# Gate and up products of an expert FFN with the weight blocks as stationary operand and the tile's rows moving

## The chip, the cores and the metric

The kernel runs on one core of a Trainium2 chip (trn2). The metric is the device time of one execution in microseconds. The time before is the median of three runs, 701.98 us (700.47 to 702.91). Engines are named as in the profile: PE is TensorE's matmuls, PEld its weight loads, DVE is VectorE, ACT is ScalarE, POOL is GpSimd, SP the engine that issues most DMAs. An engine name with a q behind it is that engine's sequencer.

## The reference

Four blocks follow each other, each added to x (8 x 112 tokens of 256 values): a one-head cross attention, an expert FFN, a 16-head cross attention, and a second expert FFN. The change lies in the two expert FFNs. Cut to that part:

```python
# layer 0: 8 experts, inner size 1024, top 2 by a Sinkhorn plan pi
g = jnp.einsum('nd,efd->enf', xf, W_gate)
u = jnp.einsum('nd,efd->enf', xf, W_up)
y = jnp.einsum('enf,edf->end', jax.nn.silu(g) * u, W_down)
for k in range(TOP_K):
    out = out + y[top_idx[:, k], n_ar] * pi[:, k:k + 1]
# layer 1: 8 experts, inner size 512, top 2 by softmax; the same form
h = jnp.einsum('td,eid->tei', x, w1)
y = h[..., INTER:] * jax.nn.silu(h[..., :INTER])
out = jnp.einsum('tei,ehi,te->th', y, w2, combine)
```

## The kernel before

Each engine has its own program, written out by hand, and the engines meet at semaphores. The order of the work is the order in which the code stands; there is no scheduler.

For an FFN, `routing` finds each token's two experts and sorts the token copies into TILES = 21 slot tiles of 128 rows, so that all rows of a tile belong to one expert. GpSimd gathers the rows (L506), TensorE turns them (L698) and they are kept in float16 as a high and a low part, `xThi` and `xTlo`, in the tile `region`: for each slot tile two blocks of 128 inner values by 128 rows. The weights come by DMA in chunks of one expert and 256 inner values (`stage`), times 256, and are split in the same way into `whi` (ScalarE, L913) and `wlo` (VectorE, L1149). A product of two such pairs takes three float16 matmuls: high by high, high by low, low by high.

A layer runs in phases of FC = 256 inner values: 4 phases in layer 0 and 2 in layer 1. Each phase goes over all 21 tiles, so there are 6 x 21 = 126 passes of a tile. All three engines walk it with one function, `pipeline`, which for s = 0 to 22 calls A(s), X(s + 2), Bf(s - 1), Cf(s - 2), and an extra step that splits a piece of the next phase's weights on ScalarE and VectorE. On TensorE these are:

- A, `gate_up` (L726): for tile s, 6 matmuls of 512 columns into bank s % 2. The stationary operand is a block of the tile's rows, the moving one is 256 gate and 256 up weights. The bank then holds 128 rows by 512 inner values.
- X, `turn_x` (L698), in the first phase of a layer only: two transposes for the tile two ahead.
- Bf, `turn_h` (L737): two float32 transposes of the product `hh`, into bank 2 or 3.
- Cf, `down` (L749): 6 matmuls of 256 columns with the turned product as stationary operand.

Between them ScalarE takes SiLU of the gate half into `sg` (`silu`, L1027), VectorE multiplies by the up half into `hh` (`product`, L1348), ScalarE copies the turned product as its high part `hThi` (`hT_high`, L1034), VectorE makes the low part `hTlo` (`hT_low`, L1354), and after the down product VectorE adds to `yacc` (`add`, L1362), or ScalarE writes it in the first phase.

The expert of a tile is known only at run time.
Of the kernel before, what the change touches and what calls it, by code (L numbers as in the profile page):

```python
# [104 lines left out]
def build(nc, a):  # L105
    ctx = ExitStack()
    with ctx:
# [5 lines left out]
        def S(name):  # L113
            if name not in sems:
                sems[name] = ctx.enter_context(nc.semaphore(name))
            return sems[name]
# [400 lines left out]
        def pipeline(A, X, Bf, Cf, extra=None):  # L517

            for s in range(TILES + 2):
                if s < TILES:  # L520
                    A(s, s % 2)
                if s + 2 < TILES:
                    X(s + 2)
                if 0 <= s - 1 < TILES:
                    Bf(s - 1, (s - 1) % 2)
                if s >= 2:
                    Cf(s - 2, s % 2)
                if extra is not None and s - 1 in EXTRA:
                    n = EXTRA.index(s - 1)
                    extra(n // 4, n // 2 % 2, n % 2)  # L530

        @block.tensor
        def _(pe):
# [153 lines left out]
            def experts(lay):  # L687

                pe.wait_ge(S("te_ready"), lay + 1)
                for s in range(TILES):  # L690
                    pe.reg_load(expert_at[s], te[0:1, s:s + 1])  # L691
                def turn_x(s):
                    g0 = lay * TILES + s
                    pe.wait_ge(S(f"rows{s}"), 16 * (lay + 1))
                    if s >= 2:
                        pe.wait_ge(S("xT_sb"), g0 - 1)
                    for k in range(KD):
                        last = pe.transpose(pb[6 + s % 2][:, k * 128:(k + 1) * 128],  # L698
                                            yacc[:, s, k * 128:(k + 1) * 128], ident[:])
                    last.then_inc(S("rows_turned"), 1)  # L700

                if lay == 0:
                    pe.wait_ge(S("vs_sb"), 2 * B)
                    pe.wait_ge(S("kl_sb"), 2 * B)
                turn_x(0)
                turn_x(1)

                for p in range(PHASES[lay]):
                    ph = sum(PHASES[:lay]) + p
                    G = ph * TILES  # L710
                    w = ph % 2
                    pe.wait_ge(S("w_lo"), (ph + 1) * E * 2)
                    pe.wait_ge(S("w_hi"), (ph + 1) * E * 2)

                    def gate_up(s, par):
                        off = pe.snap(expert_at[s], min_val=0, max_val=(E - 1) * EW)  # L716
                        if p == 0:
                            pe.wait_ge(S("xT_sb"), lay * TILES + s + 1)
                        if s >= 2:
                            pe.wait_ge(S("h_ready"), s + (G - 1))  # L720
                        elif G:
                            pe.wait_ge(S("h_ready"), G)
                        n = 0
                        for k in range(KD):
                            for st, mvg in ((xThi, whi), (xThi, wlo), (xTlo, whi)):
                                last = pe.matmul(pb[par][:, :], st[:, s, k, :], mvg[:, w, ds(off + k * 2 * FC, 2 * FC)],  # L726
                                                 start=(n == 0), stop=(n == 3 * KD - 1))
                                n += 1
                        last.then_inc(S("gu_ps"), 1)

                    def turn_h(s, par):
                        pe.wait_ge(S("h_ready"), s + (G + 1))

                        if G or s >= 2:
                            pe.wait_ge(S("hT_lo"), s + (G - 1))
                        for k in range(FC // 128):
                            last = pe.transpose(pb[2 + par][:, k * 128:(k + 1) * 128],  # L737
                                                hh[:, par, k * 128:(k + 1) * 128], ident[:])
                        last.then_inc(S("hT_ps"), 1)

                    def down(s, par):
                        off = pe.snap(expert_at[s], min_val=0, max_val=(E - 1) * EW)  # L742
                        pe.wait_ge(S("hT_lo"), s + (G + 1))
                        if G or s >= 2:
                            pe.wait_ge(S("y_acc"), s + (G - 1))
                        n = 0
                        for k in range(FC // 128):
                            for st, mvg in ((hThi, whi), (hThi, wlo), (hTlo, whi)):
                                last = pe.matmul(pb[4 + par][:, 0:D], st[:, par, k, :],  # L749
                                                 mvg[:, w, ds(off + KD * 2 * FC + k * D, D)],  # L750
                                                 start=(n == 0), stop=(n == 3 * (FC // 128) - 1))
                                n += 1
                        last.then_inc(S("y_ps"), 1)

                    pipeline(gate_up, turn_x if p == 0 else lambda s: None, turn_h, down)

            pe.wait_ge(S("attn1_in"), 16 * 9)
            pe.wait_ge(S("la_ready"), B)
# [140 lines left out]
        def _(act):  # L899
# [109 lines left out]
            def experts(lay):  # L1009
                def x_high(s):  # L1010
                    act.wait_ge(S("rows_turned"), lay * TILES + s + 1)
                    nc.scalar.copy(xThi[:, s, :, :].rearrange("p k n -> p (k n)"), pb[6 + s % 2][:, 0:KD * 128]
                                   ).then_inc(S("xT_hi"), 1)

                x_high(0)
                x_high(1)
                for p in range(PHASES[lay]):
                    ph = sum(PHASES[:lay]) + p
                    G = ph * TILES

                    def silu(s, par):
                        act.wait_ge(S("gu_ps"), s + (G + 1))
                        if s >= 2:
                            act.wait_ge(S("h_ready"), s + (G - 1))
                        elif G:
                            act.wait_ge(S("h_ready"), G)
                        nc.scalar.activation(sg[:, par, :], pb[par][:, 0:FC], ACT.Silu, scale=1.0 / WSCALE  # L1027
                                             ).then_inc(S("silu_ready"), 1)

                    def hT_high(s, par):  # L1030
                        act.wait_ge(S("hT_ps"), s + (G + 1))
                        if G or s >= 2:
                            act.wait_ge(S("y_ps"), s + (G - 1))
                        nc.scalar.copy(hThi[:, par, :, :].rearrange("p k n -> p (k n)"), pb[2 + par][:, 0:FC]  # L1034
                                       ).then_inc(S("hT_hi"), 1)

                    def split(i, v, half):
                        w_hi(((ph + 1) % 2, i * 2 + v), v, i + (ph + 1) * (E // 2), half)

                    def first_sum(s, par):  # L1040
                        act.wait_ge(S("y_ps"), s + (G + 1))
                        nc.scalar.mul(yacc[:, s, :], pb[4 + par][:, 0:D], 1.0 / WSCALE).then_inc(S("y_acc"), 1)

                    pipeline(silu, lambda s: None if p else x_high(s), hT_high,
                             lambda s, par: None if p else first_sum(s, par), split if ph + 1 < NPH else None)
# [51 lines left out]
        def _(dve):  # L1097
# [230 lines left out]
            def experts(lay):  # L1328
# [9 lines left out]
                for p in range(PHASES[lay]):  # L1338
# [3 lines left out]
                    def product(s, par):  # L1342
                        dve.wait_ge(S("silu_ready"), s + (G + 1))
                        if s >= 2:
                            dve.wait_ge(S("hT_ps"), s + (G - 1))
                        elif G:
                            dve.wait_ge(S("hT_ps"), G)
                        nc.vector.scalar_tensor_tensor(hh[:, par, :], pb[par][:, FC:2 * FC], 1.0 / WSCALE,  # L1348
                                                       sg[:, par, :], ALU.mult, ALU.mult
                                                       ).then_inc(S("h_ready"), 1)  # L1350

                    def hT_low(s, par):
                        dve.wait_ge(S("hT_hi"), s + (G + 1))
                        nc.vector.tensor_tensor(hTlo[:, par, :, :].rearrange("p k n -> p (k n)"),  # L1354
                                                pb[2 + par][:, 0:FC],
                                                hThi[:, par, :, :].rearrange("p k n -> p (k n)"), ALU.subtract
                                                ).then_inc(S("hT_lo"), 1)

# [206 lines left out]
```

## Time and profile before

| | us |
|---|---|
| median of three runs | 701.98 |
| the profiled execution | 705.11 |
| its span | 703.4 |
| TensorE busy, matmuls | 555.7 |
| TensorE busy, weight loads | 388.3 |
| VectorE busy | 446.8 |
| ScalarE busy | 306.6 |
| GpSimd busy | 146.8 |

The span is the time from the first to the last instruction of the profiled execution; 1.7 us lie around it. Busy times of the engines overlap. A matmul's duration includes the way through the array, so matmuls that follow each other overlap too, and their pace is read from their starts. In stretches of 40 equal slices one slice is 17.6 us. The expert stage of layer 0 lies at about 188 to 380 us, that of layer 1 at about 590 to 688 us.

### The profile page before, as it was taken

Reading aid. Unit: us, or ns where it says so; the run is one execution under the profiler, and the core shown is the slowest. Engines: PE = TensorE matmul, PEld = TensorE weight load, DVE = VectorE, ACT = ScalarE, POOL = GpSimd, SP = SyncE. Lnnn points to the kernel's source line nnn. Section 1 sums busy time; section 2 is a strip of 40 time slices with the busy share of each in tenths; the row PEclk is TensorE's granted clock in tenths of the full one; section 3 lists DMA queues with packets and bytes.
Section 4 is the critical chain, followed back from the end, with each engine's and each line's share of the span. In section 5 each row is a group of like instructions: output and inputs, shape, how many; then the busy total and the mean of one; then the engine's idle time right before and its main releaser. Section 6 shows DMA issues by size and latency. Waiting matters only on the chain.

```text
span 703.4 us, 13541 instructions
## 1 busy us (share of the span) xinstructions
PE 555.7 (79%) x4057; PEld 388.3 (55%) x4057; DVE 446.8 (64%) x1205; ACT 306.6 (44%) x726; POOL 146.8 (21%) x171
## 2 busy tenths in 40 slices
PE   3857668784399999999995699898898516999990
PEld 2646554343266666666663477676676313665660
DVE  1584845565177688788785456878877273775454
ACT  0433445452287655554552024434445304784230
POOL 2011020001720000000465222222221007301441
PEclk9975655556599999999998557989999857999996
DMA  9461414456654344345363921312222023730116
GB/s 232 154 217 50 177 53 159 144 174 194 216 135 147 118 140 138 129 138 179 128 220 118 206 81 34 97 52 87 88 89 85 17 87 98 201 131 16 61 61 180
DMA packets 34078, 88.47 MB, mean 126 GB/s; under 512 B 4648, under 2 KB 21744, under 8 KB 33856
## 3 DMA queue, kind: packets, MB, share of 16 engines
q1 hardware_dynamic: 29984, 76.63, 34.6%
q0 software_dynamic: 4032, 11.02, 5.2%
q8 instruction: 38, 0.62, 0.4%
q14 instruction: 24, 0.20, 0.1%
HBM read 68.62 MB, written 20.55 MB: 127 GB/s over the span
## 4 chain that ended last, share of the span: by engine, by line
PE 64%; DVE 19%; issue 7%; DMA 4%; ACT 4%; POOL 1%; SPq 1%; DVEq 0%; ACTq 0%; POOLq 0%
PE bank L726 23%; PE bank L749 11%; PE bank L802 6%; DVE region L1454 5%; PE bank L737 4%; PE bank L630 2%; PE bank L866 2%; PE bank L698 1%; DMA region<-normal_rows,gi 1%; PE bank L840 1%; PE bank L591 1%; PE bank L822 1%; PE bank L851 1%; PE bank L580 1%; PE bank L653 1%
## 5 line engine op out<-in xcount | busy, mean ns | idle before, releaser
L726 PE MATMUL bank<-whi,region 128*128 x504 | 172.1, 384 | 1.2 <-DVE region L1331 1.2
L1149 DVE SCALAR_TENSOR_TENSOR wlo<-stage,whi 128x768 f16<-128x768 f32 (+1 forms) x96 | 91.3, 958 | 20.5 <-ACT whi L913 20.1
L726 PE MATMUL bank<-wlo,region 128*128 x252 | 96.7, 384 | 0.0
L1027 ACT ACTIVATE sg<-bank 128x256 f32<-128x256 f32 x126 | 48.3, 383 | 105.0 <-PE bank L726 104.4
L513 POOL DMA_INDIRECT token_results<-region,si x42 | 48.4, 1153 | 216.8 <-DVE region L1362 215.6
L1348 DVE SCALAR_TENSOR_TENSOR hh<-bank,sg 128x256 f32<-128x256 f32 x126 | 53.3, 423 | 60.5 <-ACT sg L1027 54.1
L1070 ACT ACTIVATE region<-bank 125x336 f32<-125x336 f32 x128 | 54.9, 453 | 80.5 <-PE bank L851 78.7
L913 ACT ACTIVATE whi<-stage 128x768 f16<-128x768 f32 (+1 forms) x96 | 80.4, 846 | 10.7 <-DMA stage<-in_wst 10.7
L726 PEld LDWEIGHTS bank<-whi,region 128*128 128x128 f16 x504 | 49.8, 99 | 49.6 <-issue 4.0
L749 PE MATMUL bank<-whi,hThi 128*128 x252 | 68.8, 273 | 1.1 <-DVE hTlo L1354 0.9
L1454 DVE TENSOR_REDUCE region<-bank 112x1 f32<-112x375 f32 x128 | 65.1, 539 | 7.2 <-PE bank L840 6.6
L749 PE MATMUL bank<-whi,hTlo 128*128 x252 | 68.7, 273 | 0.0
L749 PE MATMUL bank<-wlo,hThi 128*128 x252 | 68.7, 273 | 0.0
L506 POOL DMA_INDIRECT region<-normal_rows,gi x42 | 40.8, 972 | 106.3 <-DVE gi L1323 94.1
L1354 DVE TENSOR_TENSOR hTlo<-bank,hThi 128x256 f16<-128x256 f32 x126 | 52.4, 416 | 2.3 <-ACT hThi L1034 2.3
L840 PE MATMUL bank<-wlo,region 64*112 64x375 f16 x128 | 41.6, 395 | 12.6 <-DVE region L1454 12.2
L737 PE MATMUL bank<-ident,hh 128*128 128x128 f32 x252 | 48.4, 274 | 1.1 <-DVE hh L1348 0.9
L1034 ACT CAST hThi<-bank 128x256 f16<-128x256 f32 x126 | 47.2, 374 | 3.9 <-PE bank L737 3.9
L737 PEld LDWEIGHTS bank<-ident,hh 128*128 128x128 f32 x252 | 33.9, 141 | 19.0 <-DVE hh L1348 2.8
L802 PE MATMUL bank<-xnT,wq 128*128 128x112 f32 x256 | 41.0, 328 | 1.7 <-DVE upd L1441 1.3
L851 PE MATMUL bank<-region,wlo 64*125 64x112 f16 x384 | 41.0, 239 | 1.2 <-ACT region L1070 1.1
L802 PEld LDWEIGHTS bank<-xnT,wq 128*128 128x128 f32 x256 | 38.3, 238 | 4.8 <-DVE upd L1441 2.4
(235 smaller groups left out, 901.3 us busy)
## 6 DMA issues: line engine op xcount, KB each, us to landing
stage<-in_wst SPq DMA_DIRECT2D x48, 768.0 KB, 4.0
values<-region SPq DMA_DIRECT2D x8, 750.0 KB
wlo<-keys SPq DMA_DIRECT2D x8, 750.0 KB, 10.9
region<-values SPq DMA_DIRECT2D x8, 750.0 KB
keys<-region SPq DMA_DIRECT2D x24, 187.5 KB
whi<-token_results SPq DMA_DIRECT2D x16, 224.0 KB, 5.3
region<-in_ctxT SPq DMA_DIRECT2D x8, 187.5 KB
region<-in_ctxN SPq DMA_DIRECT2D x8, 187.5 KB
```

Of the source, the lines that this page charges most:

```text
L513: pool.indirect_dma_start(out=y_dram, out_offset=bass.IndirectOffsetOnAxis(ap=si[:, s:s + 1], axis=0), in_=yacc[:, s, :], in_offset=None). ...
L726: last = pe.matmul(pb[par][:, :], st[:, s, k, :], mvg[:, w, ds(off + k * 2 * FC, 2 * FC)], start=(n == 0), stop=(n == 3 * KD - 1))
L737: last = pe.transpose(pb[2 + par][:, k * 128:(k + 1) * 128], hh[:, par, k * 128:(k + 1) * 128], ident[:])
L749: last = pe.matmul(pb[4 + par][:, 0:D], st[:, par, k, :], mvg[:, w, ds(off + KD * 2 * FC + k * D, D)], start=(n == 0), stop=(n == 3 * (FC ...
L802: last = pe.matmul(w[:, m * T:(m + 1) * T], wq1[:, k, at_:at_ + 128], xnT[:, 0, k, :], start=(k == 0), stop=(k == 1))
L840: pe.matmul(pb[n % 3][0:T, 0:KEYS], qpk[r:r + 64, b % 3, g, :], kpk[r:r + 64, b % 3, g, :], start=True, stop=True).then_inc(S("ss_ps"), 1)
L913: nc.scalar.mul(whi[:, c[0], ds(c[1] * EW + half * (EW // 2), EW // 2)], stage[:, v, half * (EW // 2):(half + 1) * (EW // 2)], WSCALE).the ...
L1070: nc.scalar.activation(eT[:, n % (2 * HP), :], pb[3 + n % 2][0:KC, 0:NKC * T], ACT.Exp, scale=DK ** -0.5).then_inc(S("e_ready"), 1)
L1149: nc.vector.scalar_tensor_tensor(wlo[:, w, at], stage[:, v, half * (EW // 2):(half + 1) * (EW // 2)], WSCALE, whi[:, w, at], ALU.mult, ALU ...
L1348: nc.vector.scalar_tensor_tensor(hh[:, par, :], pb[par][:, FC:2 * FC], 1.0 / WSCALE, sg[:, par, :], ALU.mult, ALU.mult).then_inc(S("h_read ...
L1354: nc.vector.tensor_tensor(hTlo[:, par, :, :].rearrange("p k n -> p (k n)"), pb[2 + par][:, 0:FC], hThi[:, par, :, :].rearrange("p k n -> p ...
L1454: nc.vector.tensor_reduce(amax[:, half, g, at:at + 1], pb[n % 3][0:T, 0:KEYS], AX.X, ALU.max).then_inc(S("max_ready"), 1)
```

## The change

`gate_up` exchanges its operands. The stationary operand is now a block of 128 gate or up weights, the moving one is a block of the tile's rows, 128 columns. For each of the four blocks m (two of gate, two of up) and each half k there are three matmuls, 24 per tile for 6. The bank then holds 128 inner values of block m by 128 rows, which is the form that `down` wants, so `turn_h` goes away, and `hT_high` and `hT_low` read `hh` itself. The waits follow: ScalarE's high part waits for `h_ready`, and VectorE's product waits until the low part of the tile two before has been taken from the same half of `hh`. The first half of the bank is still gate and the second up, so `silu` and `product` keep their slices.

```diff
-                        n = 0
-                        for k in range(KD):
-                            for st, mvg in ((xThi, whi), (xThi, wlo), (xTlo, whi)):
-                                last = pe.matmul(pb[par][:, :], st[:, s, k, :], mvg[:, w, ds(off + k * 2 * FC, 2 * FC)],
-                                                 start=(n == 0), stop=(n == 3 * KD - 1))
-                                n += 1
+                        for m in range(2 * FC // 128):
+                            n = 0
+                            for k in range(KD):
+                                at = k * 2 * FC + m * 128
+                                for st, mvg in ((whi, xThi), (whi, xTlo), (wlo, xThi)):
+                                    last = pe.matmul(pb[par][:, m * 128:(m + 1) * 128], st[:, w, ds(off + at, 128)],
+                                                     mvg[:, s, k, :], start=(n == 0), stop=(n == 3 * KD - 1))
+                                    n += 1
                         last.then_inc(S("gu_ps"), 1)
-
-                    def turn_h(s, par):
-                        pe.wait_ge(S("h_ready"), s + (G + 1))
-
-                        if G or s >= 2:
-                            pe.wait_ge(S("hT_lo"), s + (G - 1))
-                        for k in range(FC // 128):
-                            last = pe.transpose(pb[2 + par][:, k * 128:(k + 1) * 128],
-                                                hh[:, par, k * 128:(k + 1) * 128], ident[:])
-                        last.then_inc(S("hT_ps"), 1)
...
-                    pipeline(gate_up, turn_x if p == 0 else lambda s: None, turn_h, down)
+                    pipeline(gate_up, turn_x if p == 0 else lambda s: None, lambda s, par: None, down)
...
-                        act.wait_ge(S("hT_ps"), s + (G + 1))
+                        act.wait_ge(S("h_ready"), s + (G + 1))
...
-                        nc.scalar.copy(hThi[:, par, :, :].rearrange("p k n -> p (k n)"), pb[2 + par][:, 0:FC]
+                        nc.scalar.copy(hThi[:, par, :, :].rearrange("p k n -> p (k n)"), hh[:, par, :]
...
-                            dve.wait_ge(S("hT_ps"), s + (G - 1))
+                            dve.wait_ge(S("hT_lo"), s + (G - 1))
...
-                                                pb[2 + par][:, 0:FC],
+                                                hh[:, par, :],
```

TensorE's instructions for one tile's gate/up products, outside the first phase of a layer. Before, this is all of it:

```order
L726 ISA [waits h_ready]
L726 MATMUL bank1<-whi,region 128x512
L726 REGISTER_ALU
L726 MATMUL bank1<-wlo,region 128x512
L726 MATMUL bank1<-whi,region 128x512
L726 ISA
L726 MATMUL bank1<-whi,region 128x512
L726 REGISTER_ALU
L726 MATMUL bank1<-wlo,region 128x512
L726 MATMUL bank1<-whi,region 128x512
```

In the changed program the first two of eight such groups of four rows:

```order
L728 ISA [waits h_ready]
L728 MATMUL bank0<-region,whi 128x128 x2
L728 REGISTER_ALU
L728 MATMUL bank0<-region,wlo 128x128
L728 ISA
L728 MATMUL bank0<-region,whi 128x128 x2
L728 REGISTER_ALU
L728 MATMUL bank0<-region,wlo 128x128
```

The pair of register instructions stood ahead of three matmuls of 512 columns and stands ahead of three of 128; it comes 8 times for 2. (The operand named last is the stationary one.)

Also on TensorE, the seam between the gate/up products of one tile and the down product of an earlier one. Before:

```order
L726 MATMUL bank1<-wlo,region 128x512
L726 MATMUL bank1<-whi,region 128x512
L737 MATMUL bank2<-ident,hh 128x128 [waits hT_lo,h_ready]
L737 MATMUL bank2<-ident,hh 128x128
L749 ISA [waits y_acc,hT_lo]
L749 MATMUL bank5<-whi,hThi 128x256
L749 REGISTER_ALU
```

And changed:

```order
L728 REGISTER_ALU
L728 MATMUL bank0<-region,wlo 128x128
L741 ISA [waits y_acc,hT_lo]
L741 MATMUL bank4<-whi,hThi 128x256
L741 REGISTER_ALU
```

The two transposes and their waits are gone; the down product follows the gate/up products directly and has the same instructions as before.

## Rows read from the trace of the kernel before

**Rows 1.** The page: busy time, share and instructions of TensorE; its granted clock in 40 slices.
```profile
PE 555.7 (79%) x4057; PEld 388.3 (55%) x4057; DVE 446.8 (64%) x1205; ACT 306.6 (44%) x726; POOL 146.8 (21%) x171
...
PEclk9975655556599999999998557989999857999996
```
**Rows 2.** Windows, core 0: length, then busy us by engine, PEclk, DMA share, GB/s.
```profile
core 0: us, PE busy (x) PEld busy (x) DVE busy (x) ACT busy (x) POOL busy (x), PEclk, DMA share, GB/s
250.00:270.00 20.00, 20.00 (x130) 13.06 (x129) 16.89 (x36) 11.48 (x26) 0.00 (x0) 1.00 0.41 141
...
520.00:540.00 20.00, 17.29 (x261) 13.19 (x259) 17.30 (x45) 10.04 (x26) 4.77 (x6) 1.00 0.21 69
```
**Rows 3.** Chain of waits: start us, us, what; one first-phase piece, then one tile.
```profile
210.94 0.22 PE bank L698 x2
...
270.72 0.22 PE bank L737 x2
270.94 0.66 PE bank L749 x6
271.60 1.29 PE bank L726 x6
```
**Rows 4.** Groups of instructions by line, 240 to 286 us: busy, mean ns, idle.
```profile
L1149 DVE SCALAR_TENSOR_TENSOR wlo<-stage,whi 128x768 f16<-128x768 f32 x16 | 15.3, 957 | 0.3 <-ACT whi L913 0.3
...
L1348 DVE SCALAR_TENSOR_TENSOR hh<-bank,sg 128x256 f32<-128x256 f32 x21 | 8.9, 424 | 8.7 <-ACT sg L1027 6.9
L1354 DVE TENSOR_TENSOR hTlo<-bank,hThi 128x256 f16<-128x256 f32 x21 | 8.7, 415 | 0.3 <-ACT hThi L1034 0.3
L1362 DVE SCALAR_TENSOR_TENSOR region<-bank,region 128x256 f32<-128x256 f32 x20 | 8.3, 416 | 0.0
...
L1034 ACT CAST hThi<-bank 128x256 f16<-128x256 f32 x21 | 7.7, 367 | 0.7 <-PE bank L737 0.7
```
**Rows 5.** Weight loads of L681 and L851, by line (ns min/median/max) and in time.
```profile
L681 PEld LDWEIGHTS bank<-region x8: 103/104/118, 577.3 to 577.5; 112*128 112x128 f16 x8
...
L851 PEld LDWEIGHTS bank<-region,wlo x3: 129/133/135, 540.0 to 540.1; 64*125 64x125 f16 x3
...
540.02 0.24 PEld L851 LDWEIGHTS bank<-region,wlo 64*125 64x125 f16 x3 [0.56 <-ACT region L1070]
```
**Rows 6.** TensorE's register instructions, 265.45 to 266.6 us, then 258.9 to 260.1 us.
```profile
L749 PEldq FUSED_REGOPS  x2: 46/46/46, 265.5 to 265.7; - x2
L749 PEldq ALU_OP  x2: 32/32/32, 265.6 to 265.9; - x2
...
L726 PEldq FUSED_REGOPS  x2: 46/46/46, 266.1 to 266.3; - x2
L726 PEldq ALU_OP  x2: 32/32/32, 266.2 to 266.4; - x2
...
L749 PEldq FUSED_REGOPS  x2: 46/46/46, 259.0 to 259.3; - x2
...
L726 PEldq ALU_OP  x2: 32/32/32, 259.8 to 260.0; - x2
```
**Rows 7.** Timeline of weight loads at a phase's end, after a wait.
```profile
239.73 0.10 PEld L749 LDWEIGHTS bank<-whi,hThi 128*128 128x128 f16 x1 [0.45 <-issue]
239.81 0.10 PEld L749 LDWEIGHTS bank<-wlo,hThi 128*128 128x128 f16 x1
239.85 0.10 PEld L749 LDWEIGHTS bank<-whi,hTlo 128*128 128x128 f16 x1
```
**Rows 8.** TensorE's sequencer, whole span: copy of a register, two of its waits.
```profile
L742 PEldq MOVE  x126: 29/29/29, 193.4 to 685.1; - x126
...
L745 PEldq EVENT_SEMAPHORE  x124: 51/51/51, 198.0 to 685.2; - x124
...
L696 PEldq EVENT_SEMAPHORE  x38: 51/51/51, 188.2 to 630.2; - x38
```
**Rows 9.** Chain of waits at the end of a phase: the transposes' piece.
```profile
238.29 0.45 PE bank L737 x2
```
**Rows 10.** Chain of waits at the start of layer 0's expert stage.
```profile
187.81 2.74 PE bank L726 x6
```

More of the change, by code:

```diff
@@ L1344, in product @@
                         if s >= 2:
-                            dve.wait_ge(S("hT_ps"), s + (G - 1))
+                            dve.wait_ge(S("hT_lo"), s + (G - 1))
                         elif G:
-                            dve.wait_ge(S("hT_ps"), G)
+                            dve.wait_ge(S("hT_lo"), G)
                         nc.vector.scalar_tensor_tensor(hh[:, par, :], pb[par][:, FC:2 * FC], 1.0 / WSCALE,
```

## The prediction

> **What bounds the kernel now.** I read the page first. TensorE is busy for 79% of the span, more than any other engine, and its granted clock is high over the two expert stages [rows 1]. A busy TensorE is not yet the bound, so next came the stretches: between 250 and 270 us TensorE is busy for 20.00 of 20.00 us at a granted clock of 1.00, with VectorE at 16.89 [rows 2]. The chain of waits says the same for this stage. It never leaves TensorE, and repeats per slot tile: six gate/up matmuls 1.29 us, two transposes 0.22 us, six down matmuls 0.66 us, together 2.17 us [rows 3]. In the first phase of each layer the transposes of x (L698) add 0.22 us, so 2.39 us. The expert stages run 126 such tiles, 84 at 2.17 and 42 at 2.39 us: some 283 us of the span. VectorE is next in line: in one whole phase of 21 tiles its four groups sum to 15.3 + 8.9 + 8.7 + 8.3 = 41.2 us, 1.96 us a tile [rows 4].
>
> So the array is the bound, and the change touches just that. But TensorE is two things: the array, and the sequencer that feeds it. The last view I read is that of the sequencer's own instructions, since the change gives it most of the new work.
>
> **The array's side.** The change removes two transposes per tile, 0.22 us on the path. The gate/up products keep their number of streamed columns, 6 x 512 = 24 x 128 = 3072, in 24 matmuls for 6. The six at 512 columns pass in 1.29 us, 0.215 each, and the six at 256 columns in 0.66, 0.110 each [rows 3]. Halved again that is 0.055 us for 128 columns (an estimate), 24 of them 1.33 us: 0.04 more than now. Does a weight load hide under so short a matmul? No row has 128 columns in float16 with a load each, so it is bounded. Below: eight loads of 128 columns take 0.2 us from the first start to the last, under 30 ns each (I take 27), with matmuls of 21 columns between them. Above: three loads of 125 columns at L851, with 112 moving columns, cover 0.24 us with 0.13 us for one, so they start about 55 ns apart [rows 5]. Both are at most about a matmul's 55 ns, so I take the load as hidden. The array would then need 1.33 + 0.66 = 1.99 us a tile. **By the array alone** the change is worth 0.18 x 126 = 23 us.
>
> Against that 27 ns load and 55 ns matmul stands a rule. The Trainium skill, page "TensorE: Matmul & The Clock Gate", section "Back-to-back issue gap", says that a sustained stream of weight load and matmul pairs runs at about 81 ns each at 128 columns. By it the 24 matmuls would take 1.94 us and not 1.33. The rows at 21 and 112 columns speak against it; none shows 128.
>
> **The sequencer's side.** Each weight block's address depends on the tile's expert, so it comes from a register. Before each use of a new address the sequencer executes a register instruction: now, per tile, 4 in the gate/up products and 4 in the down product. In the changed order there is a pair for each of the 8 combinations of half k and block m, 16 in the gate/up part, and still 4 in the down part.
>
> What does one cost? Two windows are read for the same piece of program: the four of L749, one MOVE of L716 and the four of L726, nine instructions with their matmuls between. In the first window they start from 265.5 to 266.4, in the second from 259.0 to 260.0 [rows 6]. Eight steps in 0.9 to 1.0 us, so 0.11 to 0.13 us per step, though the instructions last only 32 to 46 ns. One or two load-and-matmul pairs lie in a step and hardly lengthen it: a MOVE that is followed by none costs little less, and in the new order the pattern is the same, two pairs and one pair by turns. I take **0.12 us a step**. That the array feels it is seen where its queue has run empty. After a wait, the down product's second weight load starts 0.08 us after the first, where an address lies between, and the third 0.04 us after the second, where none does [rows 7]. The array could take loads 27 ns apart.
>
> Now the count. A tile outside the first phase has 20 register instructions, two MOVEs and one wait of its own (L745) [rows 8]: 23 steps, **2.76 us**. In the first phase the waits at L720 and L696 make it 25 steps, 3.00 us. Before, it was 12 to 14 steps, at most 1.7 us, beside 2.17 us or more of array work. Now the sequencer needs 2.76 us and the array 1.99, so the cover is gone and the sequencer sets the pace. Gate/up alone is 17 steps, 2.04 us, for 1.33 us of array work.
>
> - Tiles outside the first phases: 84 x (2.76 - 2.17) = 49.6 us more.
> - Tiles of the first phases: 42 x (3.00 - 2.39) = 25.6 us more.
> - At the end of each phase the last tile's chain runs in the open: SiLU, product, transpose, high part, low part. The transposes are 0.45 us of it [rows 9] and drop out, six times: 2.7 us less.
> - ScalarE and VectorE read the product from hh in SBUF and not a bank. Their 0.37 and 0.42 us of now [rows 4] might change by a tenth or so of a us; both engines wait within a 2.76 us tile, so this costs nothing. Only if the pace fell to 1.99 would VectorE's 1.96 be near.
> - The three changed waits: ScalarE's high part waits for the product directly, and VectorE's product waits for the low part of two tiles earlier (L1348 behind L1354). That was done a tile before. Nothing queues behind it.
> - Weight chunks (SP), the row gathers and scatters (POOL) are issued per tile or ahead of a phase. A longer tile gives each more time.
>
> Sum: +72 us on the profiled execution's 705.1, so 777; its median of three runs lies 3.1 lower, so **774 us**. Outside the expert stages no instruction changes.
>
> By the bounds of the step: at 0.11 us a tile has 2.53 and 2.75 us, +42 us, 744; at 0.13 it has 2.99 and 3.25, +102 us, 804. The upper end also stands for slower supply: TensorE's instructions per tile about double.
>
> **The rivals.**
> 1. *The register work stays hidden* and the array is the bound at 1.99 us, with VectorE at 1.96 just under it. Then 126 x 0.18 = 23 us are won: **679 us**. For it: the sequencer is now ahead of the array, and steps in a profiled execution could be longer than in others; yet all profiled work is only 3.1 us longer. Against it: rows 6 and 7. The sign turns where 23 steps fit into 2.17 us, at 0.094 us a step.
> 2. *Loads do not overlap matmuls of 128 columns.* 27 + 55 = 82 ns per pair, 1.97 us for 24, 2.63 us a tile. If the sequencer is cheaper than I think, this bounds: 84 x 0.46 + 42 x 0.46 - 3 = +55 us, **757 us**. With the sequencer at 2.76 it would be covered. Against it: L851's loads start 55 ns apart with matmuls of 112 columns between them. The Trainium skill's figure of 81 ns, above, would be this mechanism.
> 3. *The clock falls.* The array would stream for 1.99 of 2.76 us, 72%, where it now streams without pause. At the 1.2 GHz level, six 512-column matmuls took 2.74 us while it rose from there [rows 10]; the tile's array work would double to some 3.9 us, and 126 x 1.7 = 214 us more would be 916 us; with a third of the tiles there, some 820 with the sequencer's cost on the rest. Against it: 520 to 540 us has a clock of 1.00 with gaps in TensorE's work [rows 2], and at the lower level the array would be busy without pause, as it was at 188 us before the clock rose.
>
> **How the numbers follow.** The sequencer as bound: 0.73, 774 us. Rival 1: 0.11. Rival 2: 0.08. Rival 3: 0.08. The range is that of the step's bounds, 745 to 805, and holds rival 2; rivals 1 and 3 are left out, 0.19. A measurement can tell about 0.3% from no change, 2.1 us. Faster is rival 1 less a sliver for a step price near 0.094 us: 0.11; same 0.01; slower 0.88.
>
> **What would show it.** In the changed profile, outside the first phases: tiles 2.76 us apart; VectorE and ScalarE idle more; the chain's gate/up part some 2 us per tile; weight loads of L728 in threes per 0.24 us, with gaps put down to issue; register instructions of L728 in two kinds, 8 and 8 per tile, 1008 of each, about 0.12 us apart without a pause; the clock at 1.00. Wrong would be: matmuls of L728 55 ns apart throughout (rival 1), 82 ns apart (rival 2), a granted clock well under 0.9 between 200 and 400 us (rival 3).

## The result and the profile after

The changed kernel takes 779.62 us (median of 4 runs, 774.63 to 788.22), the kernel before beside it 702.44 us (700.47 to 706.52). The ratio is 1.107, with a 95% interval of 1.101 to 1.112: 77 us slower. The ratio compares fast runs alone; the execution of 788.22 us was in a slower state and is not in it. The profiled execution took 774.63 us, its span is 772.9 us.

In the profiles the changed gate/up products are L728 (L726 before), the down product is L741 (L749), SiLU L1019, the product L1340, the high part L1026, the low part L1346. The transposes of `hh` have no line any more.

The page, busy time and instructions by engine, then TensorE in 40 slices and its granted clock. It answers to [rows 1]:

```profile
PE 609.9 (79%) x6073; PEld 455.3 (59%) x6073; DVE 451.1 (58%) x1205; ACT 311.4 (40%) x726; POOL 147.8 (19%) x171
...
PEclk9966665786999999999999787999999559999996
```

TensorE has 2016 more matmuls: 18 more in each of 126 tiles, less 2 transposes each. Its share, 79%, is what it was. This is the row that misleads: a matmul's busy time includes its way through the array (one of 128 columns lasts some 220 ns in either profile of the new order, also where the next starts 56 ns after it), and short matmuls that no longer follow closely still cover most of the span. The same window of the expert stage as in [rows 2] says a little more:

```profile
core 0: us, PE busy (x) PEld busy (x) DVE busy (x) ACT busy (x) POOL busy (x), PEclk, DMA share, GB/s
250.00:270.00 20.00, 19.39 (x218) 14.51 (x218) 11.38 (x23) 8.44 (x19) 0.00 (x0) 1.00 0.26 89
...
286.00:306.00 20.00, 19.23 (x218) 14.75 (x216) 13.68 (x28) 9.20 (x20) 0.00 (x0) 1.00 0.35 120
```

The clock is 1.00. TensorE is busy for 19.39 of 20 us, VectorE for 11.38 where it was 16.89, ScalarE for 8.44 where it was 11.48. Part of that loss is the place of the window: in the changed kernel a phase begins at about 251 us, and before it lay in the middle of one. In the middle of the phase, 286 to 306 us, VectorE has 13.68 and ScalarE 9.20 us, about four fifths of before: tiles come more slowly. How slowly is in the chain of waits (start us, us, what), which answers to [rows 3]:

```profile
261.90 0.33 PE bank L741 x3
262.23 1.82 PE bank L728 x24
264.04 0.10 issue
264.14 0.83 PE bank L741 x6
264.97 1.94 PE bank L728 x24
266.91 0.09 issue
267.00 0.88 PE bank L741 x6
267.87 1.81 PE bank L728 x24
269.69 0.09 issue
269.78 0.82 PE bank L741 x6
270.60 1.85 PE bank L728 x24
```

From 262.23 to 270.60 us lie three tiles, 2.79 us each, where there were 2.17. The 24 matmuls take 1.81 to 1.94 us, the same six down matmuls 0.82 to 0.88 where they took 0.66, and there is a piece "issue": the array waits for nothing that the profile shows except its next instruction. No other engine is in the chain. The timeline of the weight loads (start us, us, engine, line) has the pattern inside a tile:

```profile
265.07 0.11 PEld L728 LDWEIGHTS bank<-region,whi 128*128 x2
265.17 0.10 PEld L728 LDWEIGHTS bank<-region,wlo 128*128 x1
265.31 0.11 PEld L728 LDWEIGHTS bank<-region,whi 128*128 x2
265.40 0.10 PEld L728 LDWEIGHTS bank<-region,wlo 128*128 x1
265.55 0.11 PEld L728 LDWEIGHTS bank<-region,whi 128*128 x2
265.64 0.10 PEld L728 LDWEIGHTS bank<-region,wlo 128*128 x1
265.79 0.11 PEld L728 LDWEIGHTS bank<-region,whi 128*128 x2
```

Three pairs of load and matmul start per 0.24 us: from 265.07 to 265.79 us three such groups. In each group there are two register instructions. Those of L728 in a piece of this tile, and over the whole span (ns min/median/max, first and last start); they answer to [rows 6]:

```profile
L728 PEldq FUSED_REGOPS  x7: 46/46/46, 265.0 to 266.5; - x7
L728 PEldq ALU_OP  x7: 32/32/32, 265.1 to 266.6; - x7
...
L728 PEldq FUSED_REGOPS  x1008: 37/46/51, 184.9 to 752.1; - x168
L728 PEldq ALU_OP  x1008: 32/32/36, 185.0 to 752.3; - x168
```

The fourteen start from 265.0 to 266.6 us, 0.12 us a step, though each instruction lasts 46 or 32 ns as before. The groups that read from `hh` (busy us, mean ns, idle before); the lines before are in [rows 4]:

```profile
L1346 DVE TENSOR_TENSOR hTlo<-hh,hThi 128x256 f16<-128x256 f32 x126 | 52.3, 415 | 1.0 <-ACT hThi L1026 1.0
L1026 ACT CAST hThi<-hh 128x256 f16<-128x256 f32 x126 | 50.4, 400 | 1.3 <-PE bank L741 1.3
```

VectorE takes 415 ns as before, ScalarE 400 for 367. Neither is in the chain within a phase.

### The profile page after: what moved, and what is told of

Same layout as the page of the kernel before. It is cut to its first block, busy times and chain, and to the rows that moved or that the text cites. A ratio compares the mean times of both kernels' runs of the same rounds, so it can differ in the third digit from the quotient of the medians.

```text
span 772.9 us, 18961 instructions
## 1 busy us (share of the span) xinstructions
PE 609.9 (79%) x6073; PEld 455.3 (59%) x6073; DVE 451.1 (58%) x1205; ACT 311.4 (40%) x726; POOL 147.8 (19%) x171
## 4 chain that ended last, share of the span: by engine, by line
PE 65%; DVE 17%; issue 7%; DMA 6%; ACT 3%; POOL 1%; SPq 1%; DVEq 0%; ACTq 0%; POOLq 0%
PE bank L728 31%; PE bank L741 12%; PE bank L794 4%; DVE region L1446 4%; PE bank L698 2%; PE bank L858 1%; DMA region<-normal_rows,gi 1%; PE bank L630 1%; DMA keys<-region 1%; PE bank L832 1%; PE bank L814 1%; PE bank L580 1%; PE bank L843 1%; DMA stage<-in_wst 1%; DMA whi<-token_results 1%
## 5 line engine op out<-in xcount | busy, mean ns | idle before, releaser
L728 PE MATMUL bank<-region,whi 128*128 128x128 f16 x2016 | 248.2, 224 | 1.7 <-DVE region L1323 1.2
L728 PE MATMUL bank<-region,wlo 128*128 128x128 f16 x1008 | 218.9, 220 | 0.0
L728 PEld LDWEIGHTS bank<-region,whi 128*128 x2016 | 121.8, 98 | 60.3 <-issue 6.8
L1340 DVE SCALAR_TENSOR_TENSOR hh<-bank,sg 128x256 f32<-128x256 f32 x126 | 53.5, 424 | 124.4 <-ACT sg L1019 123.9
L1019 ACT ACTIVATE sg<-bank 128x256 f32<-128x256 f32 x126 | 48.4, 384 | 181.7 <-PE bank L728 181.7
L728 PEld LDWEIGHTS bank<-region,wlo 128*128 x1008 | 97.3, 97 | 3.9
L741 PE MATMUL bank<-whi,hThi 128*128 x252 | 69.7, 277 | 11.3 <-DVE hTlo L1346 2.4
L741 PE MATMUL bank<-whi,hTlo 128*128 x252 | 68.7, 272 | 0.0
L741 PE MATMUL bank<-wlo,hThi 128*128 x252 | 68.6, 272 | 0.0
L1346 DVE TENSOR_TENSOR hTlo<-hh,hThi 128x256 f16<-128x256 f32 x126 | 52.3, 415 | 1.0 <-ACT hThi L1026 1.0
L1026 ACT CAST hThi<-hh 128x256 f16<-128x256 f32 x126 | 50.4, 400 | 1.3 <-PE bank L741 1.3
L832 PE MATMUL bank<-wlo,region 64*112 64x375 f16 x128 | 39.2, 368 | 14.2 <-DVE region L1446 12.5
L741 PEld LDWEIGHTS bank<-whi,hThi 128*128 128x128 f16 x252 | 24.1, 96 | 34.1 <-issue 28.1
L794 PE MATMUL bank<-xnT,wq 128*128 128x112 f32 x256 | 36.8, 305 | 1.8 <-DVE upd L1433 1.3
L794 PEld LDWEIGHTS bank<-xnT,wq 128*128 128x128 f32 x256 | 34.4, 217 | 4.5 <-DVE upd L1433 2.4
```

The source lines that it names most:

```text
L728: last = pe.matmul(pb[par][:, m * 128:(m + 1) * 128], st[:, w, ds(off + at, 128)], mvg[:, s, k, :], start=(n == 0), stop=(n == 3 * KD - 1))
L741: last = pe.matmul(pb[4 + par][:, 0:D], st[:, par, k, :], mvg[:, w, ds(off + KD * 2 * FC + k * D, D)], start=(n == 0), stop=(n == 3 * (FC ...
L794: last = pe.matmul(w[:, m * T:(m + 1) * T], wq1[:, k, at_:at_ + 128], xnT[:, 0, k, :], start=(k == 0), stop=(k == 1))
```

## The experiments

The theory is that TensorE's sequencer needs about 0.12 us for each instruction of its own (register instruction, MOVE, or wait that stands alone), that the array needs 2.00 us for a tile of the new order and 2.17 of the old, and that the longer of the two sides sets the pace. The rivals are that the weight loads or the short matmuls themselves cost the time, or that the address matters where it stands and not by its number.

**One step per block address.** Two register instructions per block compute the address in `whi` and then that in `wlo`. Here both are computed in one. The values and the matmuls are the same. (`lower_val` computes an address ahead of the matmuls that use it; the constants are byte places of the blocks in `whi` and `wlo`.) The same edit to the kernel before is the control.

```diff
+def addresses(pe, off, at, bases):
+
+    byte = (off + at) * 2
+    for base in bases:
+        pe.lower_val(byte + base)
...
+LOADED, STREAMED = (33150, 82302), (32896, 82048)
...
                                 at = k * 2 * FC + m * 128
+                                addresses(pe, off, w * E * EW + at, LOADED)
...
                         for k in range(FC // 128):
+                            addresses(pe, off, w * E * EW + KD * 2 * FC + k * D, STREAMED)
```

> The changed kernel, but the high and the low block's address are computed together in one register instruction: 8 for 16 in the gate/up part, 2 for 4 in the down part. The matmuls are the same. Theory (the sequencer is the bound): 13 steps a tile, about 1.6 us, now lie under the array's 24 x 0.055 + 0.66 = 1.99 us, so a tile falls from 2.8 to 2.0 us and the time to about 680 us, below both kernels. Rival (the short matmuls themselves are slow, since a weight load does not hide under 128 columns): nothing or little is won, 757 to 780 us. If VectorE bounds at 1.96 us a tile, some 677 to 690 us.

> The kernel before with the same saving: 4 register instructions a tile for 8. Theory: the array bounds it at 2.17 us a tile with the sequencer hidden, so nothing changes but 0.1 us or so at each phase's end, 701 to 703 us. Rival (register instructions cost time wherever they stand): 126 x 4 x 0.12 = 60 us less, some 640 us.

Measured: the changed kernel with the edit takes 684.6 us (681.1 to 688.5, 6 runs), ratio to the kernel before 0.973 [0.968, 0.977]. It is 95 us faster than the changed kernel and 19 us faster than the one before, which took 703.82 us in the runs beside it. The kernel before with the edit takes 706.12 us, ratio 1.002 [0.998, 1.006]: nothing. In this profile L739 is the gate/up products and L753 the down product. The chain of waits:

```profile
262.77 0.66 PE bank L753 x6
263.42 1.34 PE bank L739 x24
264.76 0.66 PE bank L753 x6
265.42 1.34 PE bank L739 x24
266.76 0.66 PE bank L753 x6
```

The pieces of "issue" are gone. The same 24 loads and matmuls pass in 1.34 us, 56 ns each, and the down product is back at 0.66. So neither the loads nor the short matmuls cost the time. The window of 20 us, and the register instructions of the helper (L109):

```profile
250.00:270.00 20.00, 20.00 (x305) 19.32 (x303) 18.09 (x40) 12.76 (x29) 0.00 (x0) 1.00 0.50 162
...
L109 PEldq FUSED_REGOPS  x1260: 51/55/65, 187.3 to 668.2; - x180
```

TensorE is busy without pause and passes 305 matmuls where the changed kernel passed 218. VectorE, at 18.09 of 20 us, is near but not the bound. 1260 register instructions, ten a tile, stand for 2520; each lasts 55 ns.

**Steps alone, on the old matmuls.** The kernel before gets waits that have long been met, each an instruction of the sequencer's own, ahead of some of its matmuls. The matmuls stay as they were.

```diff
+                    def pad(n):
+                        if n in (2, 5, 8, 11):
+                            pe.wait_ge(S("w_lo"), (ph + 1) * E * 2)
+                            pe.wait_ge(S("w_hi"), (ph + 1) * E * 2)
...
+                                pad(n)
                                 last = pe.matmul(pb[par][:, :], st[:, s, k, :], mvg[:, w, ds(off + k * 2 * FC, 2 * FC)],
...
+                                pad(6 + n)
```

Each place has two waits but one step in the trace; the other wait has an instruction there to stand on. That is four steps more per tile; for twelve, `n in tuple(range(12))`.

> The kernel before with 4 more sequencer steps a tile: waits on weights that are long there, ahead of the third and sixth matmul of the gate/up and of the down part. Theory: 16 to 18 steps, about 1.9 us, still under the array's 2.17 us: no change, 700 to 706 us. Rival (each step costs): +60 us.

> The kernel before with 12 more sequencer steps a tile, such a wait ahead of each of the 12 matmuls. The matmuls are those of before, 512 and 256 columns, and the two transposes stay. Theory: 24 steps or a little more at 0.11 to 0.12 us, 2.7 to 2.9 us a tile, so about as slow as the changed kernel: 765 to 795 us. Rival (the changed kernel is slow by its short matmuls): 702 us, as four waits more.

Measured: with four 703.51 us, ratio 1.000 [0.997, 1.004], with tiles of 2.17 us as before and 0.25 to 0.28 us more from a phase's last SiLU to the next phase's first, where TensorE's work doesn't cover them (1.1 us over the four such places, within the noise of the medians); with twelve 779.67 us (776.61 to 786.77), ratio 1.112 [1.105, 1.119]. With twelve steps more the old matmuls are as slow as the changed kernel. Its chain, L732 being the gate/up products, L743 the transposes and L756 the down product:

```profile
263.16 1.47 PE bank L732 x6
264.62 0.22 PE bank L743 x2
264.84 1.01 PE bank L756 x6
265.86 0.05 issue
265.90 1.47 PE bank L732 x6
267.37 0.22 PE bank L743 x2
267.58 1.01 PE bank L756 x6
```

The array's work that took 2.17 us [rows 3] now takes 2.74 us. The down product is spread most, 1.01 for 0.66, since six waits stand in it; the gate/up products, with six more in 1.29 us of array work, lose only 0.18.

**The address out of the gate/up products.** All matmuls and loads stay. The 16 register instructions go, and with them the copy of the register that only they used.

```diff
-                                    last = pe.matmul(pb[par][:, m * 128:(m + 1) * 128], st[:, w, ds(off + at, 128)],
+                                    last = pe.matmul(pb[par][:, m * 128:(m + 1) * 128], st[:, w, at:at + 128],
```

> The changed kernel, but the gate/up products take the weight block of the first expert at a fixed address, for every tile: the choice of the expert is left out of these products (the down products keep it). All 24 matmuls and weight loads of a tile stay, the 16 address instructions of the gate/up part go. Theory (the sequencer's steps set the pace): 7 steps are left, 0.9 us, so the array bounds at 1.99 to 2.00 us a tile as in e1_one_step: 680 to 690 us, 0.97 to 0.98 of the kernel before. Rival (reading weights as the stationary operand, 24 loads, is what costs): still 2.6 to 2.8 us a tile, 755 to 780 us.

Measured: 684.0 us (680.7 to 687.0), ratio 0.972 [0.965, 0.979], with tiles of 2.00 us. The trace has 6 steps a tile and not the 7 that I expected, since the copy (L716) is gone too; with them it is no faster than with 13 in the first experiment. The rival would have stayed at 755 to 780 us.

**Saving in the gate/up products alone.** The first experiment without its line in the down product.

```diff
                         for k in range(FC // 128):
-                            addresses(pe, off, w * E * EW + KD * 2 * FC + k * D, STREAMED)
```

> The changed kernel with both block addresses computed in one register instruction in the gate/up products alone; the down products keep theirs as two. 15 steps a tile outside the first phases, 17 in them: by 0.12 us 1.80 and 2.04 us, under the array's 2.00 and 2.22. Theory (the longer of the two sides sets the pace, tile by tile): within 0.5% of e1_one_step's 0.9725 of the kernel before, some 685 us. Rival (each step that is saved buys its 0.12 us, hidden or not, down to fewer steps): two steps more than e1_one_step, 126 x 0.24 = 30 us slower than it, some 715 us.

Measured: 682.67 us (681.2 to 689.6), ratio 0.969 [0.963, 0.975]. The two steps bring nothing where the array bounds; the rival's 715 us is ruled out.

**Half of the saving.** As the last one, for two of the four blocks m.

```diff
-                                addresses(pe, off, w * E * EW + at, LOADED)
+                                if m < 2:
+                                    addresses(pe, off, w * E * EW + at, LOADED)
```

> The changed kernel with both addresses in one register instruction for half of the gate/up blocks (the gate half, two of four m) and two for the rest: 19 steps a tile, 21 in the first phases. Theory: 19 x 0.122 = 2.32 us and 21 x 0.122 = 2.56 us, still over the array's 2.00 and 2.22, so the sequencer bounds: 126 x 4 x 0.122 = 61 us less than the changed kernel, some 715 to 722 us, 1.015 to 1.03 of the kernel before. If the two halves of a tile bound apart (a queue too short to even them out), it lies above that, up to 735 us. Rival (a threshold other than the count of steps, say the queue of ready loads runs dry or does not): at either 685 or 775 us, nothing between.

Measured: 729.11 us (727.0 to 730.3), ratio 1.036 [1.030, 1.042]. It lies between, as the count of steps wants and the rival does not, but 7 us above the band that I gave first. The chain, L740 and L753 being the two products:

```profile
261.73 0.83 PE bank L753 x6
262.56 1.45 PE bank L740 x24
264.01 0.10 issue
264.11 0.83 PE bank L753 x6
264.94 1.40 PE bank L740 x24
```

The pieces of "issue" are there as in the changed kernel, so the sequencer is the bound over the whole tile. The reason that I had allowed for, two halves of a tile that bound apart, isn't needed. I had counted a saved step at its mean price, but what goes is not a whole pair of steps. Read from their starts, a register instruction with one address is followed by the next after 0.124 us, and that one after 0.113 (medians); the one with both addresses takes 0.134 to 0.138. So a fused pair saves 0.10 us and not 0.122: 504 x 0.10 = 50 us, and 779.6 - 729.1 is 50.5.

**Four steps more on the changed kernel.**

```diff
                             n = 0
+                            pe.wait_ge(S("w_lo"), (ph + 1) * E * 2)
+                            pe.wait_ge(S("w_hi"), (ph + 1) * E * 2)
                             for k in range(KD):
```

> The changed kernel with four more steps of the sequencer a tile: a wait that has long been met at the head of each of the four gate/up blocks. 27 steps a tile, 29 in the first phases. Theory: no cover is left, so each step shows in full, at the price that waits had in e5_twelve_waits, 0.10 to 0.12 us: 126 x 4 x 0.11 = 55 us (50 to 61) over the changed kernel, some 835 us, 1.18 to 1.20 of the kernel before. Rival (the pace is set by the loads or the matmuls, the steps are beside it): within 1% of the changed kernel's 779.6 us.

Measured: 836.03 us (834.2 to 841.4), ratio 1.189 [1.180, 1.197]. That is 56.4 us over the changed kernel for 504 steps, 0.112 us each (0.108 by the tiles in the table below). Four such steps in a tile of the kernel before cost nothing there.

All of them side by side. "Tile" is the time from one tile's SiLU to the next, mean of 16 tiles in the middle of a phase that is not the first of its layer, read from the trace; "steps" are the sequencer's own instructions in such a tile, counted in the trace. The medians were taken in three rounds, in which the kernel before had 702.1 to 703.8 us.

| kernel | matmuls | steps | array's need, us | tile, us | median, us |
|---|---|---|---|---|---|
| before, addresses in one step | old | 8 | 2.17 | 2.17 | 706.1 |
| before | old | 12 | 2.17 | 2.17 | 702.4 |
| before, four waits | old | 16 | 2.17 | 2.17 | 703.5 |
| before, twelve waits | old | 24 | 2.17 | 2.81 | 779.7 |
| changed, fixed block | new | 6 | 2.00 | 2.00 | 684.0 |
| changed, addresses in one step | new | 13 | 2.00 | 2.00 | 684.6 |
| changed, that in gate/up only | new | 15 | 2.00 | 2.00 | 682.7 |
| changed, that for half of gate/up | new | 19 | 2.00 | 2.39 | 729.1 |
| changed | new | 23 | 2.00 | 2.80 | 779.6 |
| changed, four waits | new | 27 | 2.00 | 3.23 | 836.0 |

Up to 16 steps the tile is the array's need, whatever the number of steps. From 19 on it is the steps times 0.117 to 0.126 us, whatever the matmuls. The first phases agree, with two steps and 0.22 us of array work more in a tile: 18 steps (before, four waits) leave it at the array's 2.39 us, 21 (half of gate/up) take 2.63. The versions with the addresses in one step are the fastest, some 18 to 20 us below the kernel before.

## Why the prediction held, and where it was off

**The bound, the count and the mechanism** came out as forecast: the sequencer, 23 and 25 steps, no other engine in the chain, the clock at 1.00. Removing steps, adding steps and doing the steps without the new matmuls all move the time as the count says.

**The price of a step** was taken as 0.12 us. Measured over a tile it is 2.80 / 23 = 0.122 and, in the first phases, 3.06 / 25 = 0.122. That is 84 x 0.04 + 42 x 0.06 = 6 us that the sum lacks. By medians a step takes 0.124 and 0.113 us by turns for register instructions, 0.106 for the wait and 0.088 for the copy, which the prediction had put at little less than 0.12; that is 0.115 on the mean. But about one step in eight starts 0.02 to 0.16 us late, which adds 0.007 us a step (the mean after a first register instruction is 0.131). So 0.12 came out well in part by luck: without the late steps a tile would take 23 x 0.115 = 2.65 us (an estimate), and starts to 0.1 us, as the prediction read them in [rows 6], can't show them. The queue that fetches instructions has 59 packets and 0.97 MB where it had 38 and 0.62, which fits the prediction's remark on slower supply; that it is the cause was not tried.

**The ends of the phases.** The sum has one tile's 0.59 us (0.61 in the first phase) more and 0.45 less there, so +0.14 to +0.16. From the last tile's SiLU to the next phase's first it was 4.92 us in the first phases and 4.5 to 4.6 in the others, and is 5.1 and 4.9 to 5.0 now: +0.2 and +0.4. The open chain also holds gate/up and down products that the sequencer now bounds, which I had left out; it is worth about 1 us in all. Where the sequencer has room these ends take 4.5 and 4.2 us (first experiment).

**Against the measured total.** From SiLU to SiLU, a phase takes 12.9 us longer if it is the first of its layer and 13.1 otherwise, so two and four take 78 us more, for 72 in the sum. The medians differ by 77. The profiled executions differ by only 69.5, because stretches that the change doesn't touch came out some 8 us shorter in this one: between the two expert stages it has 204 us where before had 209 and the other kernels here 205 to 213, and the first stage starts 3 us earlier. So the 774 us lay 6 us under the median because of the step's price above all.

**The array's side** was right though it doesn't show in the result: 1.33 us forecast and 1.34 measured for the 24 matmuls, 1.99 and 2.00 for a tile, -23 us forecast and -18 to -20 measured once the steps are out of the way (the first two tiles of a phase, 2.8 us together, gain only 0.1, and a tile 0.17 and not 0.18). The loads start 56 ns apart beside matmuls of 128 columns. The Trainium skill, page "TensorE: Matmul & The Clock Gate", section "Back-to-back issue gap", gives about 81 ns for such a pair, by which the 24 would take 1.94 us. In the changed kernel the chain happens to show 1.81 to 1.94 us, which one could take for that rule; the experiments with the same pairs at 1.34 us show that it was not.

**ScalarE and VectorE.** Free, as forecast. ScalarE's 0.37 us became 0.40, VectorE's stayed.

**The rivals.** Register work that stays hidden: no, it was hidden up to 16 steps and not from 19 on. Its time, 679 us, is near what the experiments reach when they make it hidden. Loads that don't overlap: no, 56 ns. A clock that falls: no, it is 1.00 in the window above with gaps in the array's work.

## What to carry to other kernels

In these kernels TensorE has two bounds, the array and the sequencer that feeds it. Count the instructions between the matmuls, with 0.12 us for each register instruction, copy or bare wait as a mean (0.117 to 0.126 in the versions here), and compare the sum per tile with the array's time. Cutting one long matmul into several short ones with a run-time address each multiplies the first and leaves the second as it is; before giving up on such a change, see whether the addresses can be computed in fewer instructions, since here that alone turned a loss of 77 us into a gain of 18.

The busy share of TensorE doesn't show it (97% of the window while a tile took 2.80 us for the array's 2.00). What does is a chain of waits that never leaves TensorE, holds short pieces of "issue", and in which matmuls that nobody changed have become longer.

## What the runs showed that I had not expected

- One register instruction can compute two addresses for little more than one: it lasts 55 ns for 46, and the next starts after 0.134 us, where two instructions need 0.237.
- A wait that has long been met costs TensorE's sequencer nearly as much as an address: 0.112 us each in the last experiment, with a duration of 51 ns [rows 8].
- The two sides hardly add. 16 steps beside 2.17 us and 15 beside 2.00 us, some nine tenths of the array's time, cost nothing in the tile; 19 steps, 2.39 us beside 2.00, show in full. No version lies between. The steps stand unevenly: with four waits the down product has eight of the 16, by 0.12 us 0.96 us beside 0.66 us of array work, and still costs nothing, so the sequencer runs ahead at least far enough to even that out.
- A change of operands that multiplies the weight loads of 128 by 128 by four cost the array 0.05 us a tile.
